# Attention and experts on one core: the sum of scores and relu part made by accumulating transfers, row sums from columns of ones, the row maximum on VectorE

## The chip, the core and the metric

The kernel runs on one core of a Trainium2 chip. A core has five engines that run side by side and wait for one another through semaphores: TensorE (matrix products; PE in the profile, its weight loads PEld), VectorE (DVE), ScalarE (ACT), GpSimd (POOL) and SyncE (SP, which here only issues transfers). Sixteen DMA engines move data between main memory (HBM) and the on-chip memory (SBUF, 128 partitions); transfers issued by SP are on a hardware queue, those issued by POOL on a software queue. Matrix products land in eight PSUM banks of 128 x 512 numbers. The metric is the device time of one execution in microseconds (us).

## The reference

All is float32. `x` has 2048 rows of 256, `adj` is a 0/1 matrix of 2048 x 2048. One layer of graph attention is followed by a layer of experts:

```
def gnn(h, adj, W, a_w, a_b, fc_w, fc_b):          # h = layernorm(x)
    s1 = (h @ W[:256]) @ a_w ;  s2 = (h @ W[256:]) @ a_w
    e = s1[:, None] + s2[None, :] + a_b
    e = where(e >= 0, e, 0.2 * e)                  # leaky relu
    e = where(adj > 0, e, -9e15)
    return softmax(e, axis=1) @ (h @ fc_w + fc_b)
x = x + gnn(layernorm(x), ...)
x = x + ffn(layernorm(x))    # softmax gate over 8 experts, the best 2 of each row; relu layers 256 -> 1024 -> 256
```

Only the attention is touched by the change. Up to a constant of the row, which softmax drops, leaky relu is written as `0.2*s2 + relu(0.8*(s1 + s2 + a_b))`: a scaled score, already masked, plus a relu part made from it.

## The kernel before, in words

The 2048 rows are handled as 16 blocks t of 128 rows (the profile's stage from about 54 to 181 us; this text calls a block a row of the loop, or a row). For each block there are 2048 columns, worked in two halves of 1024; buffers `z` and `probs` exist twice (`par` is t modulo 2), `relu_part` once. The work on block t passes through the engines so:

- SP loads 128 x 2048 numbers of `adj` (1 MB) as soon as VectorE has made the scores that free the buffer (L328), and in the same place half a slab of an expert's first weights (0.5 MB, L330), which the later stage needs.
- VectorE turns the adjacency into 0 or -9e15 in place (`mask`, L853), then adds the row of scaled scores and takes the row's maximum in the same pass (`spread_s2`, L863): `z` and `z_max`.
- ACT makes the relu of the maximum (`relu_row`, L533) and of each half (`relu`, L539).
- POOL adds two one-column values for the negative maximum (`leaky`, L417, L420), then adds the relu part to `z`, half after half (L425).
- ACT takes the exponent of each half with the negative maximum as bias (`exponent`, L549); an accumulator gives the half's sum, and POOL adds the two half sums of the block before last (`total`, L411).
- TensorE turns the probabilities 128 x 128 at a time into four banks (`turn`, L1235). ACT copies each bank rounded (`pt_hi`, L513), VectorE writes what the rounding lost (`pt_lo`, L868).
- TensorE multiplies with the values, which are kept in the same two parts: `pt_hi` with `v_hi`, `pt_hi` with `v_lo`, `pt_lo` with `v_hi` (`attend`, L1247, 48 products a block).
- VectorE divides by the row sum and adds to `x_sb` (`finish_rows`, L874, L877) and takes the statistics of the next layernorm (L817).

The order on each engine is written out by hand, and every engine takes its instructions strictly in that order. On ACT one step of the loop is: exponent of block t+1, first half; rounding of quarter 2 of block t; relu of block t+2, first half; rounding of quarter 3; exponent of t+1, second half; rounding of quarter 0 of t+1; relu of t+2, second half; rounding of quarter 1 of t+1. On TensorE the products with quarter q of block t stand ahead of the turning of quarter q of t+1. VectorE runs one block further ahead with masks and scores (t+3). Ahead of the loop the values are made (`value`, L1224, columns 256 and 257 of that product carry s1), rounded by ACT (`v_hi`) and finished by VectorE (`rest_value`, L908, L910), with the first blocks' relu, sums and exponents in between; on POOL 16 sums with a bias (L406) stand ahead of block 0.

After the attention come the second layernorm, the gate and the sorting of rows to experts, and from about 225 us the expert tiles. There POOL issues two kinds of transfers of 128 rows of 1 KB: gathers (L462) and scatters that accumulate into the output in HBM (L478).

Of the kernel before, what the change touches and what calls it, by code (L numbers as in the profile page):

```python
# [16 lines left out]
F32 = mybir.dt.float32  # L17
F32R = mybir.dt.float32r
# [5 lines left out]
P = 128  # L24
# [8 lines left out]
def graph_attention_experts(nc, x, adj, gnn_w, a_w, a_b, fc_w, fc_b, gate_w, gate_b, w1, b1, w2, b2, out):  # L33
# [30 lines left out]
    with ctx:  # L64
# [28 lines left out]
        relu_max = sb("relu_max", [P, 2])  # L93
        e_max = sb("e_max", [P, 2])
        neg_max = sb("neg_max", [P, 2])
        half_sums = sb("half_sums", [P, T, 2])
        row_sum = sb("row_sum", [P, T])
# [26 lines left out]
        A = LOW + E * FB * D * 4  # L124
        B, C, X, Z = A + 16 * K, A + 32 * K, A + 48 * K, A + 64 * K

        v_hi = at("v_hi", LOW, [P, T, D], F32R)
        v_lo = at("v_lo", LOW + 16 * K, [P, T, D], F32R)
        s2_rows = at("s2_rows", LOW + 32 * K, [P, N])
        adj_sb = at("adj_sb", LOW + 40 * K, [P, 2, N])  # L130
        relu_part = at("relu_part", LOW + 56 * K, [P, N])
# [125 lines left out]
        s1_ready = sem("s1_ready"); preloaded = sem("preloaded")  # L257
        mask_ready = sem("mask_ready"); z_ready = sem("z_ready"); relu_ready = sem("relu_ready")
        e_max_ready = sem("e_max_ready"); e_ready = sem("e_ready"); probs_ready = sem("probs_ready")
        sum_ready = sem("sum_ready")  # L260
# [45 lines left out]
        def _(sp):  # L306
# [33 lines left out]
            sp.wait_ge(e_ready, 2 * T)  # L340
# [12 lines left out]
        def _(pool):  # L353
# [54 lines left out]
            def total(t):  # L408

                pool.wait_ge(probs_ready, 2 * t + 2)  # L410
                pool.tensor_tensor(row_sum[:, bass.ds(t, 1)], half_sums[:, bass.ds(t, 1), 0],  # L411
                                   half_sums[:, bass.ds(t, 1), 1], ALU.add).then_inc(sum_ready, 1)

            def leaky(t, par):

                pool.wait_ge(relu_ready, 3 * t + 1)
                pool.tensor_tensor(e_max[:, par:par + 1], z_max[:, par:par + 1],  # L417
                                   relu_max[:, par:par + 1], ALU.add).then_inc(e_max_ready, 1)
                pool.wait_ge(e_max_ready, t + 1)
                pool.tensor_tensor(neg_max[:, par:par + 1], e_max[:, par:par + 1], minus_one[:, :], ALU.mult)\  # L420
                    .then_inc(neg_max_ready, 1)
# [8 lines left out]
            with pool.Fori(1, T // 2) as k:  # L430
                for par in range(2):
                    total(2 * k + par - 2)
                    leaky(2 * k + par, par)
            total(T - 2)
            total(T - 1)

# [74 lines left out]
        def _(act):  # L511
# [18 lines left out]
            def relu_row(t, par):  # L530

                act.wait_ge(z_ready, t + 1)
                act.activation(relu_max[:, par:par + 1], z_max[:, par:par + 1], ACT.Relu,  # L533
                               scale=(1 - SLOPE) / SLOPE, bias=s1_pos[:, bass.ds(t, 1)]).then_inc(relu_ready, 1)

            def relu(t, par, half):

                cols = slice(half * N // 2, (half + 1) * N // 2)
                act.activation(relu_part[:, cols], z[:, par, cols], ACT.Relu, scale=(1 - SLOPE) / SLOPE,  # L539
                               bias=s1_pos[:, bass.ds(t, 1)]).then_inc(relu_ready, 1)  # L540

            def exponent(t, par, half):
                cols = slice(half * N // 2, (half + 1) * N // 2)
                act.wait_ge(e_ready, 2 * t + half + 1)
# [4 lines left out]
                act.activation(probs[:, par, cols], z[:, par, cols], ACT.Exp, bias=neg_max[:, par:par + 1],  # L549
# [899 lines left out]
```

## Time and profile before

| | us |
|---|---|
| median of 3 runs (485.77 to 487.09) | 485.8 |
| the profiled execution | 488.24 |
| its span, first to last instruction | 486.5 |
| busy in the span: PE / DVE / ACT / POOL | 451.4 / 371.1 / 320.3 / 286.1 |

Times in the rows below are microseconds from the start of the span; "mean ns" and the three durations of one group are nanoseconds. An entry in square brackets is the idle time just ahead of an instruction, and which instruction ended it. The page's chain of work that ended last is followed back only to 224 us, into the expert stage, so the attention stage is read from stretches, waits and the order of its instructions. The granted clock of TensorE was 0.976 of full speed in the mean.

### The profile page before, as it was taken

The page shows a single profiled execution, that of the slowest core. Times are in us where ns is not written, and L with a number is a line of the kernel's source. Part 1 is how long each engine was busy: PE and PEld are TensorE (multiplying, and loading weights), DVE is VectorE, ACT ScalarE, POOL GpSimd, SP SyncE. Part 2 cuts the span into 40 slices and gives each one's busy share as a digit, 9 for nine tenths or more (in the row PEclk, how much of TensorE's full clock was granted, in tenths as well). Part 3 has the DMA queues.
Part 4 walks back from the last instruction along what each step waited for, and adds up shares of the span by engine and source line. Part 5 has one row for each costly group of instructions (what it writes and reads, how often), then busy time and mean ns, then how long its engine had stood idle before and what let it go on. Part 6 is the DMA issues. An engine that isn't in the chain of part 4 may idle for free.

```text
span 486.5 us, 11102 instructions
## 1 busy us (share of the span) xinstructions
PE 451.4 (93%) x3617; PEld 434.1 (89%) x3617; DVE 371.1 (76%) x644; ACT 320.3 (66%) x582; POOL 286.1 (59%) x258
## 2 busy tenths in 40 slices
PE   7686799999999999986999999999999999999992
PEld 7676799989999994966999999999999999999981
DVE  4987799999999782893598888787878788656680
ACT  1565788888878864102586766666666666779980
POOL 1499799999999800086415555555555544556312
PEclk9898899999999999998899999999999999999997
DMA  7415345454639009972102222212222222232000
GB/s 250 188 42 218 131 172 219 160 228 139 249 135 331 11 2 315 349 245 64 39 7 45 44 43 43 43 35 43 43 43 41 43 32 34 36 45 39 14 5 2
DMA packets 28543, 50.66 MB, mean 104 GB/s; under 512 B 3633, under 2 KB 23169, under 8 KB 26465
## 3 DMA queue, kind: packets, MB, share of 16 engines
q1 hardware_dynamic: 21024, 40.96, 23.8%
q0 software_dynamic: 7488, 9.32, 11.1%
q8 instruction: 17, 0.28, 0.2%
q14 instruction: 14, 0.11, 0.1%
HBM read 41.87 MB, written 9.31 MB: 105 GB/s over the span
## 4 chain that ended last, share of the span: by engine, by line
PE 47%; ACT 2%; DVE 1%; issue 1%; DMA 1%; POOLq 0%; POOL 0%; ACTq 0%; DVEq 0%
PE bank L1399 22%; PE bank L1361 18%; PE bank L1378 5%; PE bank L1344 2%; PE bank L1404 1%; ACT h_full L713 1%; DMA x_rows<-xn_dram,gather_now 1%; ACT w_full L513 0%; DVE h_lo L1120 0%; POOLq L64 0%; DVE h_hi L1118 0%; DVE w_lo L1095 0%; DVE last_lo L1095 0%; DVE w_lo L1075 0%; ACT w_hi L513 0%
## 5 line engine op out<-in xcount | busy, mean ns | idle before, releaser
L478 POOL DMA_INDIRECT out<-y_sb,add_now x39 | 71.8, 1842 | 103.3 <-ACT y_sb L723 80.8
L425 POOL TENSOR_TENSOR z<-z,relu_part 128x1024 f32<-128x1024 f32 x32 | 105.8, 3325 | 1.0 <-ACT relu_part L539 1.0
L713 ACT ACTIVATE h_full<-bank,b_cols 128x256 f32<-128x256 f32 (+1 forms) x184 | 69.8, 446 | 49.4 <-DVE h_lo L1120 47.0
L1399 PE MATMUL bank<-w_hi,h_hi 128*128 128x256 f32 x304 | 86.6, 285 | 0.9 <-DVE w_lo L1095 0.9
L513 ACT ACTIVATE w_hi<-w_sb 128x1024 fp32r x76 | 78.1, 1059 | 13.3 <-PE bank L1361 11.9
L1399 PE MATMUL bank<-w_hi,h_lo 128*128 128x256 f32 x304 | 86.0, 283 | 0.0
L1399 PE MATMUL bank<-w_lo,h_hi 128*128 128x256 f32 x304 | 86.0, 283 | 0.0
L1247 PE MATMUL bank<-v_hi,pt_hi 128*128 128x256 f32 x256 | 78.4, 306 | 5.2 <-DVE v_lo L910 2.7
L1361 PE MATMUL bank<-xt_hi,w_hi 128*128 128x256 f32 x256 | 74.9, 292 | 0.0
L1361 PE MATMUL bank<-xt_lo,w_hi 128*128 128x256 f32 x256 | 73.4, 287 | 0.0
L1361 PE MATMUL bank<-xt_hi,w_lo 128*128 128x256 f32 x256 | 73.3, 287 | 0.0
L1247 PE MATMUL bank<-v_hi,pt_lo 128*128 128x256 f32 x256 | 72.9, 285 | 0.0
L1247 PE MATMUL bank<-v_lo,pt_hi 128*128 128x256 f32 x256 | 72.8, 285 | 0.0
L1095 DVE TENSOR_TENSOR w_lo<-w_sb,w_hi 128x1024 fp32r<-128x1024 f32 x44 | 51.9, 1222 | 20.9 <-ACT w_hi L513 20.8
L1399 PEld LDWEIGHTS bank<-w_hi,h_hi 128*128 128x128 f32 x304 | 58.3, 192 | 1.1 <-issue 1.1
L462 POOL DMA_INDIRECT x_rows<-xn_dram,gather_now x39 | 44.2, 1134 | 24.0 <-issue 15.2
L1399 PEld LDWEIGHTS bank<-w_lo,h_hi 128*128 128x128 f32 x304 | 58.3, 192 | 0.0
L1399 PEld LDWEIGHTS bank<-w_hi,h_lo 128*128 128x128 f32 x304 | 58.3, 192 | 0.0
L1247 PEld LDWEIGHTS bank<-v_hi,pt_hi 128*128 128x128 f32 x256 | 49.4, 193 | 9.9 <-DVE pt_lo L868 7.0
L1120 DVE TENSOR_TENSOR h_lo<-h_full,h_hi 128x512 fp32r<-128x512 f32 x78 | 54.0, 692 | 2.7
L1118 DVE CAST h_hi<-h_full 128x512 fp32r<-128x512 f32 x78 | 33.4, 428 | 27.2 <-PE bank L1399 23.8
L549 ACT ACTIVATE probs<-z,neg_max 128x1024 f32<-128x1024 f32 x32 | 36.9, 1152 | 20.7 <-POOL z L425 18.3
(192 smaller groups left out, 1088.1 us busy)
## 6 DMA issues: line engine op xcount, KB each, us to landing
adj_sb<-adj SPq DMA_DIRECT2D x16, 1024.0 KB, 4.8
w_sb<-L_ffn_W SPq DMA_DIRECT2D x16, 512.0 KB, 5.6
w_sb<-L_ffn_W SPq DMA_DIRECT2D x8, 1024.0 KB, 12.4
x_sb<-x SPq DMA_DIRECT2D x4, 512.0 KB, 5.9
out<-x_sb SPq DMA_DIRECT2D x4, 512.0 KB, 6.7
xn_dram<-xn SPq DMA_DIRECT2D x4, 512.0 KB, 5.3
x_rows<-xn_dram,gather_now POOLq DMA_INDIRECT x39, 2.9
out<-y_sb,add_now POOLq DMA_INDIRECT x39, 3.8
```

The lines of the kernel that those rows point to most:

```text
L425: pool.tensor_tensor(z[:, par, cols], z[:, par, cols], relu_part[:, cols], ALU.add)\
L462: pool.indirect_dma_start(out=x_rows[:, par, h, :], out_offset=None, in_=xn2_dram, in_offset=bass.IndirectOffsetOnAxis(ap=gather_now[:, pa ...
L478: pool.indirect_dma_start(out=out, out_offset=bass.IndirectOffsetOnAxis(ap=add_now[:, par, h:h + 1], axis=0), in_=y_sb[:, par, h, :], in_o ...
L513: return act.activation(dst, src, ACT.Copy)
L549: act.activation(probs[:, par, cols], z[:, par, cols], ACT.Exp, bias=neg_max[:, par:par + 1], accum_out=half_sums[:, bass.ds(t, 1), half]) ...
L713: act.activation(h_full[:, b % 2, i * n:(i + 1) * n], h_bank[k][:, i * n:(i + 1) * n], ACT.Relu, bias=b1_cols[:, bass.ds(e * FB + m * b + ...
L1095: vec.tensor_tensor(lo[:, rows, :].unsqueeze(1), w2_sb[:, bass.ds(e, 1), rows, :], hi[:, rows, :].bitcast(F32).unsqueeze(1), ALU.subtract) ...
L1118: vec.tensor_copy(hi, full).then_inc(h_hi_ready, 1)
L1120: vec.tensor_tensor(h_lo[:, blocks, cols], full, hi.bitcast(F32), ALU.subtract)\
L1247: mm = pe.matmul(attn_bank[par][:, 0:D], left[:, q, cols], right[:, block_j, :], start=(block_j == 0 and n == 0), stop=(block_j == T - 1 a ...
L1361: mm = pe.matmul(h_bank[b][:, i * TILE:(i + 1) * TILE], left[:, d, cols], right[:, par, d, :], start=(n == 0), stop=(n == len(passes) - 1))
L1399: mm = pe.matmul(y[:, 0:D], left[:, fb, rows], right[:, fb, :], start=(fb == 0 and right is hi and left is h_hi), stop=False)
```

## The change

POOL's 32 additions of `relu_part` to `z` become 32 transfers from `relu_part` to `z`, issued by POOL, that accumulate; ACT's exponent waits for the transfer's semaphore, one for each buffer and half. `v_hi` grows by two columns of ones for each block, so that the products of `v_hi` (258 columns in place of 256) also give the row sum in column 256 of the bank; the accumulator reads and POOL's totals go, and the reciprocal reads the bank. The relu of the maximum on ACT and the two small operations on POOL go; VectorE makes the negative maximum with two operations on one column (`max_above`, `negate_max`). The memory layout moves by 1 KB.

```diff
+            pool.tensor_copy(v_hi[:, :, D:DX], ones[:, 0:2 * T].rearrange("p (t c) -> p t c", c=DX - D))\
+                .then_inc(v_ones, 1)
             def leaky(t, par):
-                pool.wait_ge(relu_ready, 3 * t + 1)
-                pool.tensor_tensor(e_max[:, par:par + 1], z_max[:, par:par + 1],
-                                   relu_max[:, par:par + 1], ALU.add).then_inc(e_max_ready, 1)
...
                 for half in range(2):
                     cols = slice(half * N // 2, (half + 1) * N // 2)
-                    pool.wait_ge(relu_ready, 3 * t + 2 + half)
-                    pool.tensor_tensor(z[:, par, cols], z[:, par, cols], relu_part[:, cols], ALU.add)\
-                        .then_inc(e_ready, 1)
+                    pool.wait_ge(relu_ready, 2 * t + 1 + half)
+                    pool.sem_inc(pool_passed, 1)
+                    pool.dma_start(z[:, par, cols], relu_part[:, cols], accum_op=ALU.add)\
+                        .then_inc(e_in[par][half], 16)
...
-            def relu_row(t, par):
...
+            def exponent(t, par, half, turn):
                 cols = slice(half * N // 2, (half + 1) * N // 2)
-                act.wait_ge(e_ready, 2 * t + half + 1)
+                act.wait_ge(e_in[par][half], 16 * turn + 16)
...
-                act.activation(probs[:, par, cols], z[:, par, cols], ACT.Exp, bias=neg_max[:, par:par + 1],
-                               accum_out=half_sums[:, bass.ds(t, 1), half]).then_inc(probs_ready, 1)
+                act.activation(probs[:, par, cols], z[:, par, cols], ACT.Exp, bias=neg_max[:, par:par + 1])\
+                    .then_inc(probs_ready, 1)
...
+            def max_above(t, par):
...
+                vec.tensor_scalar(max_less[:, par:par + 1], z_max[:, par:par + 1], -(1 - SLOPE) / SLOPE,
+                                  s1_pos[:, bass.ds(t, 1)], ALU.mult, ALU.subtract).then_inc(max_less_ready, 1)
+            def negate_max(t, par):
...
+                vec.scalar_tensor_tensor(neg_max[:, par:par + 1], max_less[:, par:par + 1], 0.0,
+                                         z_max[:, par:par + 1], ALU.min, ALU.subtract).then_inc(neg_max_ready, 1)
...
-                vec.wait_ge(sum_ready, t + 1)
-                vec.reciprocal(row_rcp[:, bass.ds(t, 1)], row_sum[:, bass.ds(t, 1)]).then_inc(rcp_ready, 1)
                 vec.wait_ge(attn_psum, t + 1)
+                vec.reciprocal(row_rcp[:, bass.ds(t, 1)], attn_bank[par][:, D:D + 1]).then_inc(rcp_ready, 1)
...
-                    passes = ((pt_hi, v_hi), (pt_hi, v_lo), (pt_lo, v_hi))
+                    passes = ((pt_hi, v_hi, DX), (pt_hi, v_lo, D), (pt_lo, v_hi, DX))
```

On POOL, from the start of the loop over the blocks, this stands in the kernel before (ISA and REGISTER_ALU rows are the sequencer's own arithmetic):

```order
L430 ISA
L411 ISA [waits probs_ready]
L411 REGISTER_ALU
L411 TENSOR_TENSOR row_sum<-half_sums 128x1
L416 ISA
L417 TENSOR_TENSOR e_max<-z_max,relu_max 128x1 [waits relu_ready]
L419 REGISTER_ALU
L420 TENSOR_TENSOR neg_max<-e_max,minus_one 128x1 [waits e_max_ready]
L424 REGISTER_ALU
L425 TENSOR_TENSOR z<-z,relu_part 128x1024 [waits relu_ready]
```

And in the kernel after, from the last bias sums ahead of the loop to the end of its first block (the four transfers of the first two blocks are one row):

```order
L404 TENSOR_TENSOR x_sb<-x_sb,fcb_rows 128x256 x15
L406 CAST v_hi<-ones 128x16x2
L415 DMA z<-relu_part 128x1024 [waits relu_ready] x4
L420 UNCONDITIONAL_BRANCH
L420 ISA
L415 DMA z<-relu_part 128x1024 [waits relu_ready]
L413 REGISTER_ALU
L415 DMA z<-relu_part 128x1024 [waits relu_ready]
```

Nothing but the issues of the transfers is left on POOL in the loop, and the copy of the ones stands between the bias sums and the first of them.

On VectorE the loop begins so in the kernel before:

```order
L868 TENSOR_TENSOR pt_lo<-bank,pt_hi 128x512 [waits pt_hi_ready]
L874 ISA [waits sum_ready]
L874 RECIPROCAL row_rcp<-row_sum 128x1
L877 ISA [waits rcp_ready,attn_psum]
L877 SCALAR_TENSOR_TENSOR x_sb<-bank,row_rcp,x_sb 128x256
```

In the kernel after, at the same place:

```order
L864 TENSOR_TENSOR pt_lo<-bank,pt_hi 128x512 [waits pt_hi_ready]
L870 ISA [waits attn_psum]
L870 RECIPROCAL row_rcp<-bank 128x1
L872 ISA [waits rcp_ready]
L872 SCALAR_TENSOR_TENSOR x_sb<-bank,row_rcp,x_sb 128x256
```

And, still in the kernel after, from the end of the score pass to the end of that step:

```order
L843 ISA z_max 128x1
L851 ISA [waits z_ready]
L851 TENSOR_SCALAR max_less<-z_max,s_pos 128x1
L863 REGISTER_ALU
L864 TENSOR_TENSOR pt_lo<-bank,pt_hi 128x512 [waits pt_hi_ready]
L859 SCALAR_TENSOR_TENSOR neg_max<-max_less,z_max 128x1 [waits probs_ready,max_less_ready]
```

The reciprocal has moved behind the wait for the last product of its block, and two one-column operations stand around the last rest of the step.

## Rows read from the trace of the kernel before

**Rows 1.** Stretches: length; busy us of PE, PEld, DVE, ACT, POOL; clock; DMA; GB/s

```profile
100.00:120.00 20.00, 19.41 (x158) 18.46 (x158) 18.59 (x24) 15.96 (x28) 19.84 (x12) 1.00 0.43 165
```

**Rows 2.** Waits, 50 to 182 us: who for whom, us in total, times, longest

```profile
ACT probs L549 <- POOL z L425: 13.6, 24, 0.7
...
DVE stats L817 <- ACT probs L549: 5.5, 12, 0.5
```

**Rows 3.** POOL in order of time: start, duration, instruction, [idle before]

```profile
106.96 6.81 POOL L425 TENSOR_TENSOR z<-z,relu_part 128x1024 f32<-128x1024 f32 x2
...
115.27 2.40 POOL L425 TENSOR_TENSOR z<-z,relu_part 128x1024 f32<-128x1024 f32 x1
```

**Rows 4.** ACT in order of time, one row of the loop

```profile
105.65 1.15 ACT L549 ACTIVATE probs<-z,neg_max 128x1024 f32<-128x1024 f32 x1 [0.49 <-POOL z L425]
...
107.28 1.13 ACT L539 ACTIVATE relu_part<-z,s_pos 128x1024 f32<-128x1024 f32 x1
...
113.96 1.15 ACT L549 ACTIVATE probs<-z,neg_max 128x1024 f32<-128x1024 f32 x1 [0.50 <-POOL z L425]
```

**Rows 5.** TensorE in order of time: the first products of two quarters

```profile
103.87 0.39 PE L1247 MATMUL bank<-v_hi,pt_hi 128*128 128x256 f32 x1
...
105.75 0.36 PE L1247 MATMUL bank<-v_hi,pt_hi 128*128 128x256 f32 x1
```

**Rows 6.** Loads issued by SP in order of time

```profile
61.83 0.33 SPq L328 DMA_DIRECT2D adj_sb<-adj  x1
...
144.90 0.33 SPq L328 DMA_DIRECT2D adj_sb<-adj  x1
```

**Rows 7.** Stretches, the two halves of one row of the loop

```profile
104.15:108.31 4.16, 3.93 (x33) 3.69 (x33) 3.45 (x7) 3.67 (x6) 4.08 (x5) 1.00 0.88 341
108.31:112.46 4.15, 4.10 (x34) 3.86 (x34) 4.15 (x5) 3.14 (x7) 4.15 (x2) 1.00 0.09 38
```

**Rows 8.** POOL in the expert stage, and landing times of line 478

```profile
301.94 1.62 POOL L478 DMA_INDIRECT out<-y_sb,add_now  x1 [4.36 <-ACT y_sb L723]
303.86 2.00 POOL L478 DMA_INDIRECT out<-y_sb,add_now  x1 [0.30 <-issue]
...
DMA to landing us min/median/max: 2.7/3.8/4.9
```

**Rows 9.** Transfers from 302 to 306.5 us: busy tenths and GB/s in 40 slices

```profile
DMA  0000000000000000001967999962000000000009
GB/s 0 0 0 0 0 0 0 0 0 0 0 0 0 0 0 0 0 0 9 118 73 118 164 191 191 182 100 18 0 0 0 0 0 0 0 0 0 0 0 91
```

**Rows 10.** VectorE in order of time, and line 853 (shortest, median, longest)

```profile
302.05 2.36 DVE L1095 TENSOR_TENSOR w_lo<-w_sb,w_hi 128x1024 fp32r<-128x1024 f32 x2 [0.64 <-ACT w_hi L513]
304.32 0.28 DVE L1127 TENSOR_SCALAR b_select<-ones,b_choice 128x128 fp32r<-128x128 f32 x1
...
L853 DVE TENSOR_SCALAR adj_sb<-adj_sb x16: 1217/1448/2637, 27.2 to 154.8; 128x2048 f32<-128x2048 f32 x16
...
104.33 0.15 DVE L874 RECIPROCAL row_rcp<-row_sum  x1
104.70 0.48 DVE L877 SCALAR_TENSOR_TENSOR x_sb<-bank,row_rcp,x_sb 128x256 f32 x1 [0.21 <-DVE row_rcp L874]
```

**Rows 11.** The beginning: POOL, ACT and PEld, then one stretch

```profile
40.19 5.69 POOL L425 TENSOR_TENSOR z<-z,relu_part 128x1024 f32<-128x1024 f32 x2
...
42.59 1.15 ACT L549 ACTIVATE probs<-z,neg_max 128x1024 f32<-128x1024 f32 x1 [4.34 <-POOL z L425]
...
39.76 0.20 PEld L1224 LDWEIGHTS bank<-fc_hi,xn_t_hi 128*128 128x128 f32 x1 [2.14 <-DVE v_lo L910]
...
40.00:42.00 2.00, 2.00 (x11) 2.00 (x11) 2.00 (x6) 0.00 (x0) 1.95 (x2) 0.50 0.67 254
```

**Rows 12.** Matmuls of 258 and of 256 columns: shortest, median, longest

```profile
L1224 PE MATMUL bank<-fc_hi,xn_t_hi x32: 280/286/494, 29.9 to 50.7; 128*128 128x258 f32 x32
...
L1247 PE MATMUL bank<-v_hi,pt_hi x256: 278/283/582, 53.9 to 180.6; 128*128 128x256 f32 x128
```

More of the change, by code:

```diff
@@ L257, in graph_attention_experts @@
         s1_ready = sem("s1_ready"); preloaded = sem("preloaded")
+        e_in = [[sem(f"e_in{par}{half}") for half in range(2)] for par in range(2)]
         mask_ready = sem("mask_ready"); z_ready = sem("z_ready"); relu_ready = sem("relu_ready")
[L259 to L260 removed]
+        max_less_ready = sem("max_less_ready"); probs_ready = sem("probs_ready")
+        v_ones = sem("v_ones")
         turned = sem("turned"); pt_hi_ready = sem("pt_hi_ready"); pt_lo_ready = sem("pt_lo_ready")
@@ L528, in normalise @@
                                bias=centre[:, t:t + 1]).then_inc(done, 1)
-            def relu_row(t, par):
-                act.wait_ge(z_ready, t + 1)
-                act.activation(relu_max[:, par:par + 1], z_max[:, par:par + 1], ACT.Relu,
-                               scale=(1 - SLOPE) / SLOPE, bias=s1_pos[:, bass.ds(t, 1)]).then_inc(relu_ready, 1)
             def relu(t, par, half):
                 cols = slice(half * N // 2, (half + 1) * N // 2)
+                if half == 0:
+                    act.wait_ge(z_ready, t + 1)
                 act.activation(relu_part[:, cols], z[:, par, cols], ACT.Relu, scale=(1 - SLOPE) / SLOPE,
                                bias=s1_pos[:, bass.ds(t, 1)]).then_inc(relu_ready, 1)
-            def exponent(t, par, half):
+            def exponent(t, par, half, turn):
                 cols = slice(half * N // 2, (half + 1) * N // 2)
-                act.wait_ge(e_ready, 2 * t + half + 1)
+                act.wait_ge(e_in[par][half], 16 * turn + 16)
                 if half == 0:
@@ L554, in round_turned, with attention @@
                 copy(pt_hi[:, q, :], turn_bank[q][:, :]).then_inc(pt_hi_ready, 1)
-            def attention(t, par):
+            def attention(t, par, half):
                 static = isinstance(t, int)
@@ L562, in attention @@
                 if following:
-                    exponent(t + 1, 1 - par, 0)
+                    exponent(t + 1, 1 - par, 0, half + par)
                 if here:
@@ L571, in attention @@
                 if following:
-                    exponent(t + 1, 1 - par, 1)
+                    exponent(t + 1, 1 - par, 1, half + par)
                 if following:
@@ L610, in _ @@
                 round_value(t)
-            exponent(0, 0, 0)
+            exponent(0, 0, 0, 0)
             act.wait_ge(s1_ready, 2)
-            relu_row(1, 1)
             relu(1, 1, 0)
@@ L616, in _ @@
                 round_value(t)
-            exponent(0, 0, 1)
+            exponent(0, 0, 1, 0)
             for t in range(10, 12):
@@ L901, in attention @@
                     spread_s2(t + 3, 1 - par)
+                    max_above(t + 3, 1 - par)
                 if following:
                     rest_turned(t + 1, 1)
+                if ahead:
+                    negate_max(t + 3, 1 - par)
             def rest_value(t):
@@ L921, in _ @@
             spread_s2(0, 0)
-            for t in range(0, 4):
+            rest_value(0)
+            max_above(0, 0)
+            rest_value(1)
+            negate_max(0, 0)
+            for t in range(2, 4):
                 rest_value(t)
             spread_s2(1, 1)
-            for t in range(4, 8):
+            max_above(1, 1)
+            rest_value(4)
+            negate_max(1, 1)
+            for t in range(5, 8):
                 rest_value(t)
@@ L1244, in attend @@
                     cols = slice(j * P, (j + 1) * P)
-                    passes = ((pt_hi, v_hi), (pt_hi, v_lo), (pt_lo, v_hi))
-                    for n, (left, right) in enumerate(passes):
-                        mm = pe.matmul(attn_bank[par][:, 0:D], left[:, q, cols], right[:, block_j, :],
+                    passes = ((pt_hi, v_hi, DX), (pt_hi, v_lo, D), (pt_lo, v_hi, DX))
+                    for n, (left, right, width) in enumerate(passes):
+                        mm = pe.matmul(attn_bank[par][:, 0:width], left[:, q, cols], right[:, block_j, :],
                                        start=(block_j == 0 and n == 0), stop=(block_j == T - 1 and n == 2))
```

53 lines of the change are left out of this document (24 added, 29 removed).

## The prediction

> **What bounds the kernel now.** I read the stretch table first, because only the attention stage is touched. Between 100 and 120 us POOL is busy 19.84 of 20 us, and TensorE 19.41 [rows 1]. A high TensorE figure does not make it the bound, so the second view is the waits of the stage: ACT's exponent waits for POOL's sum 24 times, 13.6 us in all [rows 2]. The third is POOL's own row: from one pair of sums at 106.96 to the next at 115.27 are 8.31 us, 6.81 of them the two sums [rows 3]. TensorE needs less: a quarter of a row that waits for nothing begins at 103.87 and the next at 105.75, 1.88 us, so four make 7.52 us [rows 5]. POOL is the bound by 0.8 us a row; adjacency loads go out once a row, at 61.83 and at 144.90 ten rows later, which is 8.31 each [rows 6].
>
> The loop that a new way of summing must fit is in ACT's rows [rows 4]. A second half's relu ends at 107.28 + 1.13 = 108.41, and its exponent starts at 113.96, 5.55 later. From the exponent's start a row earlier (105.65) to the end of that relu, which follows it in ACT's order, are 2.76 us; the first half's loop is built alike. So a row lasts 2.7 us plus L, the time from relu to exponent (2.76 less some 0.09 for the accumulator read that goes). A row as long as now, 8.31, allows L = 5.6 us; TensorE's 7.52 allows 4.8.
>
> **The change, part by part.**
>
> *POOL's arithmetic goes.* Sums, row total and the two small operations leave POOL; 8.31 us a row are replaced by two issues. VectorE gains as well where POOL slowed it: its mask took 1.45 us in the median and 1.22 at the least [rows 10]; that is off the path while VectorE still waits for exponents.
>
> *The sum becomes a transfer.* No transfer of this form is in the trace. The nearest is the accumulating scatter of the expert stage, 128 KB each: POOL works 1.62 us on one, and it lands 3.8 us (median) after its issue [rows 8]. The transfer slices of that stretch are 0.1125 us each; the first add is in the slices 20 to 28, one microsecond, of which the best carry 191 GB/s [rows 9]. The new one carries 128 x 1024 x 4 bytes = 512 KB. Its transfer time T is bounded below by the loads' pace: two loads, 1.5 MB, took (0.88 x 4.16) + (0.09 x 4.15) = 4.0 us of all 16 engines [rows 7], hence 1.4 us for 512 KB. It is bounded above by the scatter's mean, 128 KB in 1.0 us, hence 4.0. I take the scatter's best slices, 512 KB / 191 GB/s = 2.75 us, as its rows are 1 KB and the new ones 4 KB. L alone is then 0.1 (wake; estimate) + 3.8 - 1.0 + 2.75 = 5.65 us: a row of 8.35, no gain even with the engines to itself. With the bounds L is 4.3 to 6.9.
>
> *It meets the loads.* Each row also loads 1.5 MB, 1 of adjacency and 0.5 of weights, both issued at the end of the score pass, and the page counts both kinds of queue in shares of the same 16 engines. Two adds of 2.75 and 4.0 us of loads are 9.5 us of all engines in a row of 8.31. They can't fit, whichever half is hit. A row must then last 9.5 us and somewhat more, since each half leaves the engines alone during its issue; I take 10.0. With L = 7.3 (one half 1.65 late) the ACT loop gives the same 10.0. By the bounds of T the engines need 6.8 to 12.0 us.
>
> Loads run from the first paced row to the last adjacency load at 144.90, and behind that one the remaining weights and three stores: eleven row intervals. 11 x (10.0 - 8.31) = +18.6 us. The rows after them pay 0.04 each, nothing.
>
> *The beginning.* POOL's bias sums end shortly before its first sum, which starts at 40.19; ACT's first exponent waited 4.34 us for it and ran at 42.59 [rows 11]. Now a copy of the ones comes in between, 32 columns, a 32nd of the 1024 of a sum that took 2.40 us [rows 3]: between 0.1 and 2.4, taken as 0.3. As the two small operations ahead of the first sum go, the issue is about where that sum was, at 40.1. Landing is 3.8 + 1.75 later, 45.65, and the loads running there (0.67 of the engines from 40 to 42) make it some 46.6: +4.0. ACT takes the value rounding of later blocks behind this exponent, so value matmuls, the v rests and all that follows shift with it. Bounds: +1.7 (T = 1.4) to +6.5 (T = 4.0).
>
> *Row sums from ones.* 512 of the matmuls become 258 columns wide. Matmuls of that width stand in the trace at 282 to 286 ns against 283 [rows 12]; taking up to 3 ns each, 0 to 1.5 us over the stage. It lies in the slack TensorE gets in the longer row; only if TensorE is again the bound is it paid. The reciprocal now comes behind the last matmul of its row. Inside the stage that hides in VectorE's waits for exponents (5.5 us in 12 waits [rows 2]). At the end it doesn't: 0.15 + 0.21 (a reciprocal and the wait for it [rows 10]) = +0.3 us.
>
> *Row maximum on VectorE.* Two operations on one column, 0.15 to 0.2 us each by the nearest row (the one-column reciprocal [rows 10]), about what VectorE's mask alone gains from POOL's silence; they come several us ahead of the exponent that needs them. ACT loses its one-column relu. Nothing on the path; without the cover at most 0.4 a row. The wait of the second one, for an older pair of exponents, was already made in front of the score pass.
>
> *Sum.* 18.6 + 4.0 + 0.3 = +22.9 us. The profiled execution took 488.2 us (span 486.5, and 1.7 around it) and would take 511.1; the median of the runs is 2.4 less, 485.8, hence **509 us**. The row's uncertainty of 9.3 to 10.7 makes this case 501 to 517.
>
> **A rule against it.** Beside VectorE's two long two-input subtracts an add's issue took 1.62 us; the next one, beside a one-input selection of 0.28 us, took 2.00 [rows 8, 10]. The Trainium skill, "SBUF — State Buffer", section "SBUF: two separate sides", says that a VectorE operation in a two-port mode holds GpSimd out until it ends, and that a transfer issued from GpSimd then waits for its descriptors. By that rule the trace agrees in kind, 0.38 us for 0.28. It becomes the second rival.
>
> **The rivals.**
> 1. *Adds no faster than the scatter's mean* (T = 4.0). For it: that mean is measured; against: small rows to another memory. The engines need 12.0, a row 12.5: 11 x 4.2 = 46; three lighter rows at L = 6.9, 9.6 us: +4; beginning +6.5: 543 us.
> 2. *Issues held by the mask.* The mask (1.45 us) follows the rest of the turned block, the small reciprocal and the 0.48 us update, so it starts about 1.8 us after the rounding that both it and the first half's relu follow; the issue would run from 1.15 to 2.75. Held for the whole mask, L of that half is 7.1 alone, and on top of the crowding a row is 11.4: 11 x 3.1 + 2 x 1.5 + 4.3 = +41, 527 us.
> 3. *Crowding costs nothing*, because adds and loads use different halves of an engine's path. For it: load slices peak above their mean. Rows at 8.35, only the beginning and end remain: 490 us.
> 4. *The other side: the adds run at the loads' pace.* T = 1.4 us: the engines need 6.8, L is 4.3, and TensorE's 7.52 plus the wider matmuls, 7.6, is the bound: 14 rows x -0.7 = -9.8, beginning and end +2.0: 478 us. It decides where T falls below 2.1 us (4.0 + 2T below 8.3, L below 5.0). For it: no other limit stands in the way; against: the best slices of the only accumulating transfer measured are at half the loads' pace.
>
> A further cost could sit on top of 1 and 2: after TensorE had stood 2.14 us, until 39.76, the granted clock was 0.50, the lower level of 1.2 GHz [rows 11]; a row of 10 us has 2.5 us of pause, by the waits in two pieces.
>
> **How the numbers follow.** Forecast 0.44, rival one 0.19, two 0.12, three 0.10, four 0.15. From 486 to 545 us holds all but rival four and the top of rival one. A measurement of this kernel can't tell less than 0.3% from no change. Faster: 0.15 (rival four). Within 0.3%: 0.03, the lower edge of rival three. Slower: 0.82.
>
> **What would show it.** Adjacency loads 10 us apart in place of 8.31; ACT's exponents waiting for a transfer, 1.5 us or more, in place of POOL; the engines busy nearly all of a row's time from 60 to 160 us; landing of a sum at 5.5 us alone and about 7 beside loads; TensorE 75% busy; the first exponent near 46.6. I am wrong if sums land within 4.5 us beside loads, or if a row is under 8.3 us; a landing of 7 us without loads is rival one, issues of 3 us on POOL are rival two.

## The result and the profile after

The changed kernel takes 522.5 us (median of 4 runs, 521.0 to 523.4) against 486.1 for the kernel before in the same job: a ratio of 1.074, with a 95% interval of 1.071 to 1.078. The forecast was 509, in a range of 486 to 545. The profiled span is 520.5 us, 34.0 more than before.

From the page: the transfers, ACT's exponents, the busy tenths of the 16 DMA engines in 40 slices (13 us each), and the queue that carries the sums.

```profile
z<-relu_part POOLq DMA_DIRECT2D x32, 512.0 KB, 5.5
...
L532 ACT ACTIVATE probs<-z,neg_max 128x1024 f32<-128x1024 f32 x32 | 36.8, 1150 | 66.5 <-DMA z<-relu_part 65.7
...
DMA  7328798989999994399310222222222222222100
...
q0 software_dynamic: 12096, 26.10, 28.1%
```

The exponents' wait for POOL, 18.3 us on the page of the kernel before (13.6 of them between 50 and 182 us [rows 2]), is now a wait of 65.7 us for the transfers, and from 65 to 195 us the engines stand at 8 or 9 tenths. The last line sizes the transfer: 28.1% of 520.5 us is 146.3 us, before it was 11.1% of 486.5, 54.0; the difference over 32 sums is 2.9 us of all 16 engines each.

The loads on SP, which go out once a row: the third, the fourth and the last of them (before: [rows 6]).

```profile
58.22 0.33 SPq L326 DMA_DIRECT2D adj_sb<-adj  x1
69.12 0.33 SPq L326 DMA_DIRECT2D adj_sb<-adj  x1
...
171.10 0.33 SPq L326 DMA_DIRECT2D adj_sb<-adj  x1
```

They split the 34.0 us into three pieces. The fourth load comes at 69.12 in place of 61.83: the beginning costs 7.3. From it to the last are ten rows of 10.2 us in place of 8.31: 18.9. Behind the last one 349.4 us follow in place of 341.6: the end costs 7.8.

Three neighbouring rows of the loop as stretches (columns as in [rows 1]: length; busy time of PE, PEld, DVE, ACT, POOL; clock; DMA share; GB/s):

```profile
112.44:120.54 8.10, 7.76 (x66) 7.53 (x65) 7.00 (x13) 5.04 (x7) 2.29 (x2) 1.00 0.97 260
120.54:132.61 12.07, 8.64 (x61) 8.43 (x60) 7.08 (x13) 6.92 (x9) 1.92 (x2) 0.86 0.97 260
132.61:140.73 8.12, 8.12 (x71) 8.12 (x71) 7.09 (x13) 5.70 (x8) 1.93 (x2) 1.00 0.99 268
```

Over the ten rows, short ones of 8.1 to 8.7 us alternate with long ones of 10.7 to 13.3; in the three shown the engines' share is 0.97 or more. In the long one TensorE's clock falls. ACT's rows show the same in the time from relu to exponent:

```profile
112.70 1.14 ACT L522 ACTIVATE relu_part<-z,s_pos 128x1024 f32<-128x1024 f32 x1
...
123.37 1.15 ACT L532 ACTIVATE probs<-z,neg_max 128x1024 f32<-128x1024 f32 x1 [4.96 <-DMA z<-relu_part]
124.90 1.14 ACT L522 ACTIVATE relu_part<-z,s_pos 128x1024 f32<-128x1024 f32 x1
...
132.00 1.15 ACT L532 ACTIVATE probs<-z,neg_max 128x1024 f32<-128x1024 f32 x1 [1.52 <-DMA z<-relu_part]
```

The first relu ends at 113.84 and its exponent runs at 123.37, L = 9.5 us; one row later the relu ends at 126.04 and the exponent runs at 132.00, L = 6.0. (The exponent of a half is the second one behind its relu.) The two sums differ in where they are issued: the late one at 114.41, 2.0 us behind the row's loads (112.44), the other at 126.61, 6.1 us behind them (120.54). It is so in all ten rows: a first half issued 2.0 to 3.1 us behind the loads has its exponent 7.4 to 9.6 us after the issue, one issued 5.4 to 6.7 us behind them 5.3 to 5.4 us after. That is a pattern in the times; no run moved a load by itself.

The last sum of all has the engines to itself, relu and exponent on ACT and between them the issue on POOL:

```profile
198.87 1.14 ACT L522 ACTIVATE relu_part<-z,s_pos 128x1024 f32<-128x1024 f32 x1
...
200.59 0.84 POOL L415 DMA_DIRECT2D z<-relu_part  x1 [3.16 <-ACT relu_part L522]
...
205.10 1.15 ACT L532 ACTIVATE probs<-z,neg_max 128x1024 f32<-128x1024 f32 x1 [1.88 <-DMA z<-relu_part]
```

From the relu's end at 200.01 to 205.10 is L = 5.1.

The beginning, on POOL, VectorE and ACT (before: [rows 11]):

```profile
36.97 2.29 POOL L406 CAST v_hi<-ones 128x32 fp32r<-128x32 f32 x1
39.19 2.00 POOL L415 DMA_DIRECT2D z<-relu_part  x2
...
36.90 2.28 DVE L843 CUSTOM_DVE_ANT_0 z<-adj_sb,s_rows 128x2048 f32<-128x2048 f32 x1
...
50.76 1.15 ACT L532 ACTIVATE probs<-z,neg_max 128x1024 f32<-128x1024 f32 x1 [12.06 <-DMA z<-relu_part]
```

The first sums are issued at 39.19, but the first exponent runs at 50.76, not 42.59. The copy of the ones took 2.29 us; it began beside VectorE's score pass and ended with it (39.26 and 39.18). It did not make the issue late: in the kernel before, the first sum starts at 40.19 [rows 11]. The loss lies between the issue and the exponent. Near the end, where a load, the weights and the stores of `x` go out together, an exponent waits nearly 7 us, and the stretch behind it runs at the lower level of the clock:

```profile
184.30 1.15 ACT L532 ACTIVATE probs<-z,neg_max 128x1024 f32<-128x1024 f32 x1 [6.94 <-DMA z<-relu_part]
...
185.00:190.00 5.00, 4.50 (x21) 4.50 (x22) 3.80 (x7) 5.00 (x7) 0.95 (x1) 0.50 1.05 329
```

### The profile page after: what moved, and what is told of

It is laid out like the page before. It is cut to its first block and busy times, and to the rows that moved or that the text cites. A ratio compares the mean times of both kernels' runs of the same rounds, so it can differ in the third digit from the quotient of the medians.

```text
span 520.5 us, 10985 instructions
## 1 busy us (share of the span) xinstructions
PE 457.9 (88%) x3617; PEld 441.7 (85%) x3617; DVE 363.9 (70%) x676; ACT 312.4 (60%) x534; POOL 196.1 (38%) x211
## 3 DMA queue, kind: packets, MB, share of 16 engines
q0 software_dynamic: 12096, 26.10, 28.1%
## 5 line engine op out<-in xcount | busy, mean ns | idle before, releaser
L1255 PE MATMUL bank<-v_hi,pt_hi 128*128 128x258 f32 x256 | 80.8, 316 | 2.7 <-DVE v_lo L908 1.6
L415 POOL DMA_DIRECT2D z<-relu_part x32 | 30.7, 968 | 131.6 <-ACT relu_part L522 131.6
L532 ACT ACTIVATE probs<-z,neg_max 128x1024 f32<-128x1024 f32 x32 | 36.8, 1150 | 66.5 <-DMA z<-relu_part 65.7
L1255 PE MATMUL bank<-v_hi,pt_lo 128*128 128x258 f32 x256 | 74.7, 292 | 0.0
L1255 PE MATMUL bank<-v_lo,pt_hi 128*128 128x256 f32 x256 | 74.4, 291 | 0.0
L1243 PE MATMUL bank<-ident,probs 128*128 128x128 f32 x256 | 43.1, 298 | 30.9 <-ACT probs L532 30.9
L864 DVE TENSOR_TENSOR pt_lo<-bank,pt_hi 128x512 fp32r<-128x512 f32 x64 | 42.5, 682 | 36.4 <-ACT pt_hi L500 35.7
L1243 PEld LDWEIGHTS bank<-ident,probs 128*128 128x128 f32 x256 | 32.6, 153 | 33.1 <-issue 18.7
L449 POOL DMA_INDIRECT x_rows<-xn_dram,gather_now x39 | 47.3, 1213 | 24.0 <-issue 15.2
```

Source lines behind the costliest of these rows:

```text
L415: pool.dma_start(z[:, par, cols], relu_part[:, cols], accum_op=ALU.add)\
L449: pool.indirect_dma_start(out=x_rows[:, par, h, :], out_offset=None, in_=xn2_dram, in_offset=bass.IndirectOffsetOnAxis(ap=gather_now[:, pa ...
L864: vec.tensor_tensor(pt_lo[:, q, :], turn_bank[q][:, :], pt_hi[:, q, :].bitcast(F32), ALU.subtract)\
L1243: mm = pe.transpose(turn_bank[q][:, j * P:(j + 1) * P], probs[:, par, c:c + P], ident[:, :])
L1255: mm = pe.matmul(attn_bank[par][:, 0:width], left[:, q, cols], right[:, block_j, :], start=(block_j == 0 and n == 0), stop=(block_j == T - ...
```

## The experiments

Theory: the transfer engines are full, 4.0 us of loads and twice 2.9 us of sums in a row. Rivals: a sum takes long from issue to landing even when alone; or VectorE's mask holds the issues. A second question came up on the way: why the other parts of the change, which take work off POOL and ACT, brought nothing.

### The transfers alone

The kernel before, with the additions made by transfers; totals, maxima and the matmuls' widths as they were.

```diff
-                    pool.tensor_tensor(z[:, par, cols], z[:, par, cols], relu_part[:, cols], ALU.add)\
-                        .then_inc(e_ready, 1)
+                    pool.sem_inc(pool_passed, 1)
+                    pool.dma_start(z[:, par, cols], relu_part[:, cols], accum_op=ALU.add)\
+                        .then_inc(e_in[par][half], 16)
```

> The kernel before with the transfers alone: POOL still makes row totals and the negative maximum, products stay 256 wide. If the transfers carry the whole loss: 518 to 523 us (that of after less the copy of the ones, 2.3 us). Rival, that the new order of VectorE or the late reciprocal has a share: below 512 us.

522.4 us, ratio 1.072 (1.070 to 1.075). The first exponent, the fourth and the last load:

```profile
50.49 1.15 ACT L550 ACTIVATE probs<-z,neg_max 128x1024 f32<-128x1024 f32 x1 [12.68 <-DMA z<-relu_part]
...
69.57 0.33 SPq L328 DMA_DIRECT2D adj_sb<-adj  x1
...
169.99 0.33 SPq L328 DMA_DIRECT2D adj_sb<-adj  x1
```

Ten rows of 10.04 us, and a beginning 7.7 us longer than before, with no copy of the ones in it. The transfers carry the whole loss; ones, reciprocal and row maximum add nothing measurable beside them.

### The weights' loads later

The changed kernel with the 0.5 MB of weights taken out of each row and loaded behind the attention.

```diff
-                    sp.dma_start(w1_sb[:, bass.ds(k, 1), par, :], w1_view[:, bass.ds(k, 1), par, :])\
-                        .then_inc(w1_in, 16)
+            for e in range(E):
+                for half in range(DB):
+                    sp.dma_start(w1_sb[:, e, half, :], w1_view[:, e, half, :]).then_inc(w1_in, 16)
```

> The kernel after, with the expert weights w1 (0.5 MB a block) loaded behind the attention and not in it; adjacency stays. Theory 'crowding' (the 16 DMA engines' time a block sets the block: 4.0 us of loads and two adds of 2.9 make 9.8, measured 10.2): the loads fall to 2.7 us, the sum to 8.5, and adjacency loads stand 8.5 to 8.9 us apart. Rival 'landing' (the adds are simply slow to land, with or without loads, since issue and landing take what they take): spacing stays within 0.5 of 10.2. The whole time says little here, as 4 MB are loaded later.

508.7 us, a single run. A stretch of the stage:

```profile
120.00:160.00 40.00, 37.93 (x311) 36.36 (x310) 33.88 (x59) 30.04 (x39) 9.17 (x10) 1.00 1.01 246
```

Ten first-half issues on POOL stand 8.63 us apart. The engines are still full; a third of the loads less (1.3 us of 4.0) took 1.6 us off the row. A row of fixed landing time would not have moved.

### No loads at all

The adjacency of blocks 0 and 1 stays and is used for all blocks; weights and stores follow the attention.

```diff
-            with sp.Fori(0, T // 2 - 1) as k:
-                for par in range(2):
-                    ...
-                vec.wait_ge(adj_in[par], 16 * turn + 16)
+                if isinstance(t, int) and t < 2:
+                    vec.wait_ge(adj_in[par], 16)
```

> The kernel after without any load in the attention: weights later, the adjacency of blocks 0 and 1 used for all blocks (so its output isn't the reference's), and the four stores of x behind the attention. 'Crowding': a block is bounded by the loop of relu, transfer and exponent, 5.1 + 2.7 = 7.8 us (the one add that had the engines to itself took 5.1 from relu to exponent), and the engines are about 75% busy. 'Landing': 9.5 us or more a block.

498.4 us, a single run. Relu and exponent of one half on ACT, and its issue on POOL; then the first issues and the first exponent:

```profile
116.29 1.14 ACT L516 ACTIVATE relu_part<-z,s_pos 128x1024 f32<-128x1024 f32 x1
...
122.94 1.15 ACT L526 ACTIVATE probs<-z,neg_max 128x1024 f32<-128x1024 f32 x1 [1.97 <-DMA z<-relu_part]
...
118.01 1.08 POOL L409 DMA_DIRECT2D z<-relu_part  x1 [4.23 <-ACT relu_part L516]
...
40.22 2.56 POOL L409 DMA_DIRECT2D z<-relu_part  x2
...
46.49 1.15 ACT L526 ACTIVATE probs<-z,neg_max 128x1024 f32<-128x1024 f32 x1 [8.10 <-DMA z<-relu_part]
```

The relu ends at 117.43, so L = 5.5, and a steady row lasts 8.15 us: 5.5 and the 2.65 of the ACT loop. Crowding is gone, and the row is where POOL's sums had it: even without loads the transfers gain hardly anything. The engines' share from 100 to 140 us is 0.67, so two sums take 5.5 us of a row and one 2.7, nearly what was found beside the loads. This lies a little above the 7.8 of the theory; 0.24 of that is the issue, which took 1.08 us beside the mask and not 0.84. At the beginning the first exponent comes 6.3 us after the issue; with the loads it was 11.6.

### The end cleared

The changed kernel with the last two weight loads and the four stores of `x` behind the attention.

```diff
-            for half in range(DB):
-                sp.dma_start(w1_sb[:, E - 1, half, :], w1_view[:, E - 1, half, :]).then_inc(w1_in, 16)
+            sp.wait_ge(attn_psum, T)
+            sp.wait_ge(x1_ready, T)
```

> The changed kernel with the last two expert-weight loads and the four stores of x moved behind the attention, so that the last three rows' sums share the transfer engines with nothing but one adjacency load. Theory (the end lost 7.8 us because weights, stores and sums met on full engines): the wait before the exponent of row 15, 6.94 us at 184.30, shrinks below 3 us, and the last products come 4 to 7 us earlier; the stores then come later, so in all 515 to 520 us against 522.5. Rival (the end lost because the sums are slow by themselves at that place): that wait stays above 5 us and the time does not fall, 521 to 525.

518.5 us, ratio 1.067 (1.062 to 1.071). The exponent that waited 6.94 us, and the stretch that ran at the lower clock:

```profile
180.37 1.15 ACT L532 ACTIVATE probs<-z,neg_max 128x1024 f32<-128x1024 f32 x1 [3.39 <-DMA z<-relu_part]
...
185.00:190.00 5.00, 4.81 (x42) 4.61 (x41) 4.40 (x9) 3.29 (x6) 0.84 (x1) 1.00 0.96 183
```

The wait fell by half, a little short of the expected 3, and the clock stayed up. Of the 7.8 us at the end some 4 come from what went out there beside the sums.

### POOL's sums back, the rest of the change kept

```diff
-                    pool.dma_start(z[:, par, cols], relu_part[:, cols], accum_op=ALU.add)\
-                        .then_inc(e_in[par][half], 16)
+                    pool.tensor_tensor(z[:, par, cols], z[:, par, cols], relu_part[:, cols], ALU.add)\
+                        .then_inc(e_in[par][half], 1)
```

> The kernel after with POOL's additions back in place of the transfers; row sums from ones, maximum on VectorE and the copy of the ones stay. If the transfers alone cost the time and the other two parts are free: POOL's block is its two sums, 6.8 us, TensorE's 7.5 to 7.6 becomes the bound, adjacency loads 7.6 us apart in place of 8.3, and the time 475 to 479 us (14 blocks by -0.7, +2 for the copy of the ones at the beginning). Rival: the wider products or VectorE's two operations cost what they save: 484 to 488 us.

501.5 us, ratio 1.028 (1.026 to 1.031): a miss by 24 us. POOL has less to do than before, and the row grew to 9.2 us. POOL's first sum and VectorE's mask:

```profile
111.65 2.40 POOL L414 TENSOR_TENSOR z<-z,relu_part 128x1024 f32<-128x1024 f32 x1 [3.52 <-ACT relu_part L521]
...
112.54 2.59 DVE L832 TENSOR_SCALAR adj_sb<-adj_sb 128x2048 f32<-128x2048 f32 x1
```

The mask, 1.22 us elsewhere, took 2.59: the sum ends at 114.05, the mask at 115.13, 1.1 later. It waited for the sum to end. With that in mind the row of the kernel before reads anew, VectorE first and then POOL:

```profile
108.57 2.94 DVE L863 CUSTOM_DVE_ANT_0 z<-adj_sb,s_rows 128x2048 f32<-128x2048 f32 x1
...
113.40 1.46 DVE L853 TENSOR_SCALAR adj_sb<-adj_sb 128x2048 f32<-128x2048 f32 x1
...
109.32 4.45 POOL L425 TENSOR_TENSOR z<-z,relu_part 128x1024 f32<-128x1024 f32 x1
113.74 1.17 POOL L411 TENSOR_TENSOR row_sum<-half_sums  x1
```

The first sum runs from 106.96 to about 109.36 [rows 3]; the score pass, begun at 108.57, ends at 111.51, 2.15 behind it. The second sum, begun at 109.32, ends at 113.77, 2.26 behind the pass. The mask ends at 114.86, 1.1 behind that, and the row total with it. So they run one at a time: 2.40 + 2.15 + 2.26 + 1.09 = 7.90 us of the row's 8.31, and POOL's two small operations ahead of the next sum (L417, L420) fill the other 0.41. POOL was "busy" all along because it waited inside its instructions.

### The mask moved, with and without the change

Theory at this point: only the mask's place is bad. In the run above, and in the kernel before, the mask now stands half a row earlier.

```diff
-                    mask(t + 3, 1 - par, half + (3 + par) // 2)
...
+                    if not static or t + 4 < T:
+                        mask(t + 4, par, half + 2)
                 if following:
                     rest_turned(t + 1, 1)
```

> POOL's sums in place of the transfers, with columns of ones and the row maximum on VectorE, as in the run that gave 501.5 us, but VectorE's mask of a row now stands right behind the score pass and maximum of the row before it, one half row earlier. Theory (a row of 9.2 us there came from a mask of 2.6 us beside POOL's sum, in place of 1.2): VectorE's row falls by 1.4 us to 7.8, adjacency loads come 7.6 to 7.9 us apart, in all 479 to 484 us. Rival (VectorE is full wherever the mask stands, and another of its passes then meets the sums): rows stay at 9 us or more, 495 to 502 us.

> The kernel before, all of its sums, totals and maxima on POOL as they were, with the mask alone moved right behind the score pass of the row before. Theory (in it the mask falls beside POOL's small total, which takes 1.17 us there in place of 0.2, and POOL bounds the row): POOL's total falls to 0.2 us but the mask may meet a sum; if it meets none, a row falls from 8.3 to 7.4 us and the time to 475 to 480. Rival (the mask now meets a sum and one holds the other): a row stays at 8.3 us or grows to 9, 485 to 495 us.

The first took 502.2 us (ratio 1.032, 1.029 to 1.035), the second 503.0 (1.032, 1.029 to 1.035). In the first the mask is back at 1.22 us, but an operation on a single column now takes 1.75 us, beside POOL's sum and until its end (115.36 and 115.38):

```profile
112.97 2.39 POOL L414 TENSOR_TENSOR z<-z,relu_part 128x1024 f32<-128x1024 f32 x1 [3.68 <-ACT relu_part L521]
...
113.63 1.75 DVE L858 SCALAR_TENSOR_TENSOR neg_max<-max_less,z_max 128x1 f32<-128x1 f32 x1
```

In the second the score pass takes 4.38 us, and POOL's total, one column as well, 2.26:

```profile
107.33 4.38 DVE L863 CUSTOM_DVE_ANT_0 z<-adj_sb,s_rows 128x2048 f32<-128x2048 f32 x1
...
109.50 2.26 POOL L411 TENSOR_TENSOR row_sum<-half_sums  x1
```

The rival of the second held in kind (rows of 9.23), but it was the score pass and not the mask that met a sum, and the time went past its 495. The rival of the first held in its number (rows of 9.12), though for a narrower reason than "VectorE is full": another operation met the sum.

> The kernel of the previous run, with the copy of the ones moved to the front of POOL's program, ahead of the sums of the bias. Theory (the copy, 2.29 us beside VectorE's score pass, stands on the path to the first exponent): the first exponent comes about 2 us earlier, 477 to 482 us and about 2 us less than the run before. Rival (other work ends last at the beginning): no difference between the two beyond 0.3%.

With the copy of the ones ahead of the bias sums as well: 501.8 us (1.031, 1.028 to 1.034), no different. The first exponent came at 41.10 in place of 42.50, and the last adjacency load 1.5 us earlier; the gain didn't arrive at the end, and why was not followed up. In the run before, the copy had run clear of the score pass and taken 0.21 us, so the 2.29 of the expectation were not there to be saved.

### The one-column operation out of the sum's time

```diff
+                    negate_max(t + 3, 1 - par)
                     if not static or t + 4 < T:
                         mask(t + 4, par, half + 2)
                 if following:
                     rest_turned(t + 1, 1)
-                if ahead:
-                    negate_max(t + 3, 1 - par)
```

> The run with POOL's sums and the mask earlier (502.2 us), with the one-column negative maximum (1.75 us beside POOL's sum there) moved ahead of the mask, out of the sum's time. Theory (score pass, relu of the first half, two sums of POOL and again a score pass follow one another, since score pass and sums exclude each other: 2.28 + 1.2 + 2.4 + 0.7 + 2.4): the row stays at 8.9 to 9.5 us though VectorE has 1.5 us less to do, 498 to 506 us. Rival (VectorE is full, and every us off it counts): rows of 7.6 to 7.9, 479 to 484 us.

499.7 us (1.026, 1.024 to 1.029), rows of 8.96 us: as the theory of exclusion had it. The 1.6 us taken off VectorE came back in the score pass, which waits for the second sum (its end 116.36, the pass's 118.52):

```profile
113.97 2.39 POOL L414 TENSOR_TENSOR z<-z,relu_part 128x1024 f32<-128x1024 f32 x1 [0.47 <-ACT relu_part L521]
...
114.91 3.61 DVE L842 CUSTOM_DVE_ANT_0 z<-adj_sb,s_rows 128x2048 f32<-128x2048 f32 x1
```

### One half by POOL, the other by a transfer

If POOL and VectorE exclude each other and the engines can't carry two transfers a row, one of each should fit. `moved` is 1 in the first kernel and 0 in the second. Both halves of the first two and last two rows stay on POOL.

```diff
+                    if half == moved:
+                        pool.sem_inc(pool_passed, 1)
+                        pool.dma_start(z[:, par, cols], relu_part[:, cols], accum_op=ALU.add)\
+                            .then_inc(e_in[par][half], 16)
+                    else:
+                        pool.tensor_tensor(z[:, par, cols], z[:, par, cols], relu_part[:, cols], ALU.add)\
+                            .then_inc(p_in[par][half], 1)
```

> The changed kernel with the first half of a row summed by POOL again and only the second half by a transfer (both halves by POOL in the first two and last two rows), the maximum and the mask right behind the score pass, and the copy of the ones early. Theory (POOL's sum, VectorE's score pass and VectorE's mask exclude one another, one waiting for the end of the other; one sum less frees 2.4 us of that, and the one left falls after relu, where VectorE has only unaffected work): the engines need 4.0 + 2.9 = 6.9 us a row, VectorE and TensorE 7.6 each, so adjacency loads come 7.7 to 8.1 us apart, in all 476 to 484 us. Rival (the crowded transfer still decides: L near 6 for the half by transfer): 8.5 to 8.8 us apart, 487 to 492.

> The same kernel as the previous one with the halves exchanged: the first half by a transfer, the second by POOL. POOL's work, VectorE's work and the transfers are the same; only where POOL's sum falls differs. Theory (exclusion of POOL's sum and VectorE's score pass): POOL's sum now ends where the score pass of the next row is due, which waits for it; a row is 8.6 to 9.1 us, in all 490 to 497. Rival (what counts is the amount of work of POOL, VectorE and the transfers): as the previous run within 3 us.

With the second half by transfer: 496.9 us (1.022, 1.019 to 1.024). The later rows were near their forecast, 8.13 us, below those of the kernel before; but the first of the ten took 9.37, so that the ten lasted as long as before (83.07 us), and the beginning was 2.4 us and the end 5.4 us longer. VectorE, POOL and ACT:

```profile
112.29 2.28 DVE L855 CUSTOM_DVE_ANT_0 z<-adj_sb,s_rows 128x2048 f32<-128x2048 f32 x1
...
112.72 0.86 POOL L417 DMA_DIRECT2D z<-relu_part  x1 [2.34 <-ACT relu_part L529]
...
117.64 1.15 ACT L544 ACTIVATE probs<-z,neg_max 128x1024 f32<-128x1024 f32 x1 [1.30 <-DMA z<-relu_part]
```

The score pass is at its 2.28 us. The issue, at the same moment, is not held, and what bounds the row is L of the transfer, 5.5 with 2.7 of ACT's loop.

With the halves exchanged, the same work in all: 515.4 us (1.059, 1.056 to 1.062), rows of 8.9 and 11.5 us in turn.

```profile
109.57 2.38 POOL L420 TENSOR_TENSOR z<-z,relu_part 128x1024 f32<-128x1024 f32 x1 [1.72 <-ACT relu_part L529]
115.97 0.86 POOL L417 DMA_DIRECT2D z<-relu_part  x1 [4.02 <-ACT relu_part L529]
...
109.63 4.47 DVE L855 CUSTOM_DVE_ANT_0 z<-adj_sb,s_rows 128x2048 f32<-128x2048 f32 x1
...
124.16 1.15 ACT L544 ACTIVATE probs<-z,neg_max 128x1024 f32<-128x1024 f32 x1 [4.15 <-DMA z<-relu_part]
```

The score pass starts just behind the sum and takes 4.47 us, ending 2.15 behind it, as forecast. That the time is some 20 us above the forecast was not: the first half's transfer now goes out 1.7 us behind a load of 1.5 MB (114.29), and its exponent comes 8.2 us after the issue. In the rows on either side of it the issue came 3.1 and 4.2 us behind the load (107.01 and 127.41), and the exponent 5.7 and 4.9 us after the issue. That the transfer queues behind the load is what these times suggest; a run with the load delayed would have to show it.

### A version that beats both

The better of the two, with three edits: the mask of row 3 at its old place, the second relu ahead of a rounding that doesn't need it, and the last weights and stores behind the last transfer.

```diff
+            sp.wait_ge(e_in[1][1], 16 * (T // 2 - 2))
             for half in range(DB):
                 sp.dma_start(w1_sb[:, E - 1, half, :], w1_view[:, E - 1, half, :]).then_inc(w1_in, 16)
...
-                if following:
-                    round_turned(t + 1, 0)
                 if ahead:
                     relu(t + 2, par, 1)
+                if following:
+                    round_turned(t + 1, 0)
...
+                if static and t == 0:
+                    mask(3, 1, 1)
```

> The run with the first half on POOL and the second by a transfer (496.9 us), with three edits, each with a place of its own in the trace. One: the mask of row 3 back to its later place, where it stood 3.06 us ahead of the work for row 2 (50.37 to 53.43): the fourth adjacency load comes at about 61.8 in place of 64.18. Two: the second relu of a row ahead of the rounding of the next row's first quarter, 0.57 us off the loop from exponent to relu to transfer: the loads come 7.6 to 7.9 us apart in place of 8.13. Three: the last two weight loads and all that follows them wait for the last sum by transfer, which waited 5.37 us beside them: that wait falls below 1.5 and the time behind the last adjacency load by about 4 us. All three: 482 to 489 us. Rivals: if only one and three hold, 489 to 491; if the later rounding holds TensorE up, rows stay at 8.1 or grow, 490 to 496.

484.5 us against 486.8, ratio 0.9956 (0.9939 to 0.9973): faster than the kernel before by 0.4%. Two loads nine rows apart, and a stretch of the stage:

```profile
71.81 0.33 SPq L327 DMA_DIRECT2D adj_sb<-adj  x1
...
140.84 0.33 SPq L327 DMA_DIRECT2D adj_sb<-adj  x1
...
100.00:140.00 40.00, 40.00 (x337) 39.31 (x336) 37.29 (x62) 33.63 (x42) 17.43 (x11) 1.00 0.93 272
```

Rows of 7.67 us, with TensorE busy throughout: the bound has moved to it. The end came out as expected (the exponent's wait 0.24 in place of 5.37, 342.1 us behind the last load in place of 347.0). The beginning did not: the fourth load came at 63.19, not 61.8, so that piece gave 1.0 us of 2.4.

## Why the prediction was right, and where it was wrong

- **The main term held.** "They can't fit, whichever half is hit": the row was 10.2 us, forecast 10.0, with the engines at 0.97 and more; without weights it fell to 8.63, without loads to 8.15. T measured 2.9, forecast 2.75. L of a sum alone was 5.1, forecast 5.65; here two misses partly cancel, as the issue starts 0.58 us behind the relu (forecast 0.1) and the sum lands 4.5 us after it (forecast 5.55). Of the signs, TensorE was busy 81% of the ten rows, not 75, and the sums landed in 5.5 us in the median, not about 7. The picture "one half 1.65 late" was too even: whole rows are late in turn, and the late ones are those whose first half is issued 2.0 to 3.1 us behind the loads. Why that delays it so much is open.
- **The beginning was mis-sized**: +7.3, forecast +4.0. The step "make it some 46.6" gave the first sum 1 us for the loads beside it, when two sums and two loads of 1.5 MB (34.55 and 39.37) were under way: the exponent ran at 50.76. Without any loads it ran at 46.49, so the loads cost some 5 us there and not 1. The copy of the ones, put at 0.3, took 2.29, but that is not where the time went: the issue came at 39.19, before the forecast 40.1, and the run without the copy lost as much (first exponent at 50.49).
- **The end was mis-sized**: +7.8, forecast one row interval of 1.7 and 0.3. "The rows after them pay 0.04 each, nothing" left out that weights, stores and sums meet there; with weights and stores moved away the end still cost 3.6. Beginning and end together exceed the forecast by 9 us, and the ten rows by another 2; the other 2.4 or so up to 522.5 lie outside the span and between the profiled execution and the median.
- **The clock** was named as a further cost on top of rivals one and two, and left out of the sum. It came in the forecast's own case: 0.86 in the long row, 0.50 from 185 to 190 us.
- **The rival of held issues** was there in small. POOL's issue and VectorE's mask, in the changed kernel:

```profile
114.41 1.45 POOL L415 DMA_DIRECT2D z<-relu_part  x1 [3.17 <-ACT relu_part L522]
...
114.52 1.22 DVE L833 TENSOR_SCALAR adj_sb<-adj_sb 128x2048 f32<-128x2048 f32 x1
```

The issue ends 0.12 us behind the mask and is 0.6 longer than the 0.84 of a free one; the rival had the whole mask in it, 1.45. Beside the score pass an issue was not held (0.86). The Trainium skill, "SBUF — State Buffer", section "SBUF: two separate sides", says that a VectorE operation in a two-port mode or with two inputs in SBUF, and a GpSimd operation (one that reads SBUF, in the second case), hold a shared port for a whole instruction, whichever starts first. By that rule the runs agree: mask, score pass and the one-column operation waited for the end of a sum (2.59, 4.47, 1.75 us), while the 0.68 us subtract that reads a bank did not stretch (0.69 at most).

- **What bounds the kernel now was misread.** "POOL is the bound by 0.8 us a row", with 6.81 us of sums: 2.0 of these were POOL waiting for the score pass inside the instruction. The bound was POOL and VectorE one at a time. In the forecast's case that changed nothing, as the engines decide there. But the rule was weighed only for the issues, and not for the sums that were to be removed; for that reason the expectation for POOL's sums with the rest of the change missed by 24 us.

## What to carry to other kernels

Before moving an elementwise pass to a transfer, add up the time of all 16 engines in one round of the loop, loads, stores and the new transfers, look at where in the round each is issued, and look at the first and last rounds by themselves, where other transfers gather. An engine that is busy all the time need not be working: compare one instruction's duration in the loop with its shortest, and where it is longer, look at which operation of another engine ends at that moment. Where two engines exclude each other, moving part of the work and placing the rest beside operations that don't compete gained a little here (2 us), where moving all of it lost 36.

## What the runs showed of the hardware that was not expected

- An instruction's size can say nothing of its time: one column took 1.75 us on VectorE and 2.26 on POOL in place of 0.16 and 0.2, each until the other engine's operation ended.
- An accumulating transfer of 512 KB within SBUF took 2.9 us of the 16 engines, and landed 4.5 us after its issue at best and 13.2 at worst.
- TensorE's clock showed its lower level, 0.50, from 185 to 190 us, after TensorE had been busy for 0.40 of the 5 us before, waiting for transfers; with the end cleared it was busy for 3.43 of those 5 us, and the clock stayed at 1.00.
